# A macaron block on one core: turning-back weights folded into the scans' tables, and a first chunk that is turned raw

## The chip, the cores and the metric

The kernel runs on one core of a Trainium2 chip. The metric is the device time of one execution in microseconds (us); the time before is 613.13 us, the median of three runs (613.11 to 613.92). The engines are named as in the profile: PE (TensorE, matmul), PEld (its weight loads), DVE (VectorE), ACT (ScalarE), POOL (GpSimd) and SP (the engine that issues most DMAs).

## The reference

There are 4096 tokens of 256 numbers (`x`). Three steps follow each other, each added to `x`:

```python
x = x + 0.5 * ffn(layernorm(x))      # mixture of 8 experts, top-1, width 1024, gelu
x = x + ssm(layernorm(x))            # diagonal complex recurrence, 128 states
x = x + 0.5 * ffn(layernorm(x))      # the same experts again
# ssm: a = (1 + dt/2*A) / (1 - dt/2*A);  b = sqrt(dt) * B / (1 - dt/2*A)
#      h_t = a * h_(t-1) + b @ u_t     (complex);   y_t = Re(C @ h_t)
# layernorm without weights: (x - mean) / sqrt(var + 1e-5)
```

## The kernel before

**The two expert stages** (`ffn(1)`, `ffn(2)`) sort the tokens by expert and work through 39 tiles of up to 128 tokens. For each tile POOL gathers the rows with an indirect DMA, ACT normalises and later applies gelu, PE multiplies (product 1 at L1270, product 2 at L1292 to L1294), DVE splits numbers into two float16 parts (L950, L964, L967) and forms the result (L981, L984, with the row's mean and variance at L987 and L988), and POOL scatters the rows to DRAM (L430). PE paces these stages.

**The recurrence** lies between them and is the part that changes. The rows of `x` come back from DRAM in eight loads of 512 tokens (L367), which SP issues once every scatter of `ffn(1)` has landed. Each load is a chunk; a chunk has 512 columns, one for each token. The complex state is kept in a frame that turns with the phase of `a`, so that the scan needs only the modulus `rho`:

- ACT normalises the four row tiles of the chunk (`normalise`, L636), with `rs` (one over the deviation, POOL, L449 and L450) and `nb` (minus mean times `rs`: DVE L1113, POOL L452). PE transposes them (`turn_chunk`, L1359), ACT copies them out of PSUM (`turned`, L645), and PE multiplies them with B (`into_states`, L1372).
- DVE multiplies the result with `turn`, a table of cosines and sines (L1121), and runs two scans of 512 columns, real and imaginary, `h = rho * h + g` (L1124). It multiplies both with `back`, the table of the turning-back weights (L1133), and adds the halves (L1136): that is `hr`.
- POOL forms the start value of the next chunk's scans (`state`, L468 to L474).
- PE computes router scores from the rows (L1387, which must wait until DVE has emptied the same PSUM banks of the chunk before) and then `y` (`out_of_states`, L1404, which needs `hr`). DVE adds the scores (L1096 to L1099) and adds `y` to the rows (L1105); this is done for chunk c-1 in the body of chunk c.

Each engine's instructions stand in the order in which they are written. PE's body for chunk c is: into_states(c+1), turn_chunk(c+2), out_of_states(c). DVE's body is:

```python
mod(c)            # L1121, waits for into_states(c) and for state(c)
scans(c)          # L1124, two
logits_of(c-1); add_y(c-1)      # L1096 to L1105, wait for y(c-1)
                  # for c == 0: negative_means of the last batch of loads instead
back * zz         # L1133
hr(c)             # L1136
```

`BATCHES` says which loads are treated together for `rs` and `nb`; the last batch is loads 5 to 7, and `negative_means` for it (L1113) holds DVE until load 7 has landed. 48 products of identity matrices into an unused bank (`idle`, L1178) precede the first chunk on PE, and a few stand between its transposes.

**The tables** `turn` and `back` are built on DVE: `turn` by doubling (`double`, L778 to L781), the small sizes inside `ffn(1)`'s tile loop and the last three after its last tile, `back` by `readout` (L787, L788) after them. **After the recurrence** DVE picks the expert of each token (`route_choose`, L827 to L832), PE counts (L1220, L1221), DVE goes on with L845, and `ffn(2)` begins. **At the entry** PE transposes B, C and the biases (L1161 to L1165) before it turns the first rows; `COLUMNS` is an empty range, so `by_columns` is never true and its branches issue nothing.

## Time and profile before

| | |
|---|---|
| median of three runs | 613.13 us |
| the profiled execution's own time | 613.17 us |
| its span, first to last instruction | 611.4 us |
| mean granted TensorE clock | 0.926 |
| busy: PE, DVE, ACT, POOL | 551.8, 467.6, 409.8, 288.1 us |
| chain that ended last, by engine | PE 67%, DVE 11%, issue 6%, DMA 6%, SP's queue 4%, POOL 4%, ACT 1% |

The profile shows one execution. A timeline row has the start in us from the span's first instruction, the duration in us, the engine, the line, the operation and its operands as out<-in, and in brackets the idle time of the engine before it with what ended it. The chain of waits is followed back from the last instruction; its rows have start, duration and what the time went to. Instructions of one engine overlap a little, so that the distance between two starts is often shorter than the first one's duration. The granted clock is a share of the full 2.4 GHz; 0.50 is 1.2 GHz.

### The profile page before, as it was taken

The numbers are of one execution on the slowest core, as the hardware profiler recorded it, in microseconds if no ns is written. First come the engines' busy times: TensorE is split into PE (matmuls) and PEld (weight loads), VectorE is DVE, ScalarE is ACT, GpSimd is POOL, SyncE is SP. The second block draws the span as 40 slices with busy tenths as digits, with TensorE's granted clock in tenths as the row PEclk, the third lists the DMA queues.
The fourth block names the chain that finished last, engine by engine and source line by source line (L and its number), as shares of the span: only waits on it lengthen the run. The fifth ranks groups of instructions, "written<-read, shape, count | busy, mean of one in ns | idle before, by whom it ended". The sixth has DMA issues, their size and how long they took to land.

```text
span 611.4 us, 18700 instructions
## 1 busy us (share of the span) xinstructions
PE 551.8 (90%) x6548; PEld 508.6 (83%) x6548; DVE 467.6 (76%) x1007; ACT 409.8 (67%) x966; POOL 288.1 (47%) x326
## 2 busy tenths in 40 slices
PE   5992158999999999999989989699999999999996
PEld 5991047999999999999977767699999999999996
DVE  5789997888887788877749998666677666666674
ACT  3899977676667776676455662387766677766763
POOL 0025075655655555653245142655555555545532
PEclk9555569999999999999999996799999999999999
DMA  7999112211111121111081223111111112111210
GB/s 250 369 370 378 33 26 97 62 47 55 54 45 55 37 52 44 46 47 36 16 278 35 93 80 104 58 46 54 52 48 53 51 48 45 46 46 46 52 30 15
DMA packets 34873, 51.94 MB, mean 85 GB/s; under 512 B 6747, under 2 KB 27933, under 8 KB 34528
## 3 DMA queue, kind: packets, MB, share of 16 engines
q1 hardware_dynamic: 24800, 31.93, 15.3%
q0 software_dynamic: 9984, 18.83, 11.4%
q8 instruction: 56, 0.92, 0.6%
q14 instruction: 33, 0.27, 0.2%
HBM read 37.98 MB, written 14.59 MB: 86 GB/s over the span
## 4 chain that ended last, share of the span: by engine, by line
PE 67%; DVE 11%; issue 6%; DMA 6%; SPq 4%; POOL 4%; ACT 1%; POOLq 0%; DVEq 0%; ACTq 0%
PE banks L1270 30%; PE banks L1292 10%; PE banks L1293 10%; PE banks L1294 10%; DVE weights_arena L1124 3%; PE banks L1245 3%; DMA weights_arena<-L_attn_u 2%; PE banks L1200 2%; SPq L330 2%; DMA weights_arena<-x_after_ffn 2%; DVE weights_arena L1133 1%; POOL weights_arena L424 1%; DVE weights_arena L1121 1%; SPq L313 1%; DVE weights_arena L1105 1%
## 5 line engine op out<-in xcount | busy, mean ns | idle before, releaser
L617 ACT ACTIVATE weights_arena<-banks,b1t,inv 128x128 f32<-128x128 f32 (+7 forms) x624 | 220.1, 459 | 31.3 <-PE banks L1270 31.2
L1270 PE MATMUL banks<-weights_arena 128*128 128x128 f16 (+7 forms) x3744 | 207.0, 215 | 1.2 <-DVE weights_arena L950 1.1
L1270 PEld LDWEIGHTS banks<-weights_arena 128*128 x3744 | 199.9, 98 | 3.5 <-issue 2.5
L1292 PE MATMUL banks<-weights_arena 128*128 (+7 forms) x624 | 170.3, 273 | 0.2 <-issue 0.2
L1294 PE MATMUL banks<-weights_arena 128*128 (+7 forms) x624 | 170.2, 273 | 0.0
L1293 PE MATMUL banks<-weights_arena 128*128 (+7 forms) x624 | 170.2, 273 | 0.0
L964 DVE TENSOR_SCALAR weights_arena<-weights_arena,hscale 128x512 f16<-128x512 f32 (+5 forms) x156 | 74.7, 479 | 76.0 <-ACT weights_arena L617 75.2
L967 DVE SCALAR_TENSOR_TENSOR weights_arena<-weights_arena,hscale 128x512 f16<-128x512 f32 (+5 forms) x156 | 109.9, 704 | 5.6
L591 ACT ACTIVATE weights_arena<-banks,xscale 128x256 f16<-128x256 f32 (+7 forms) x78 | 35.5, 455 | 90.7 <-PE banks L1245 90.7
L424 POOL DMA_INDIRECT recf<-records,sorti x78 | 76.9, 986 | 23.8 <-issue 23.8
L430 POOL DMA_INDIRECT out<-weights_arena,sorti x39 | 39.5, 1014 | 78.4 <-DVE weights_arena L984 70.6
L430 POOL DMA_INDIRECT x_after_ffn<-weights_arena,sorti x39 | 39.9, 1024 | 77.0 <-DVE weights_arena L988 68.6
L1292 PEld LDWEIGHTS banks<-weights_arena 128*128 128x128 f16 (+7 forms) x624 | 62.3, 100 | 7.0 <-issue 0.7
L1294 PEld LDWEIGHTS banks<-weights_arena 128*128 128x128 f16 (+7 forms) x624 | 62.3, 100 | 6.5
L1293 PEld LDWEIGHTS banks<-weights_arena 128*128 128x128 f16 (+7 forms) x624 | 62.3, 100 | 5.7
L424 POOL DMA_INDIRECT weights_arena<-L_attn_u,sorti x39 | 46.2, 1184 | 29.0 <-DVE sorti L928 17.4
L575 ACT ACTIVATE weights_arena<-weights_arena,recf 128x256 f32<-128x256 f32 (+7 forms) x78 | 46.0, 590 | 8.8 <-DMA recf<-records,sorti 8.8
L981 DVE SCALAR_TENSOR_TENSOR weights_arena<-banks,inv,weights_arena 128x256 f32<-128x256 f32 (+7 forms) x78 | 37.6, 483 | 16.1 <-issue 5.9
L424 POOL DMA_INDIRECT weights_arena<-x_after_ssm,sorti x39 | 40.0, 1026 | 15.1 <-issue 11.6
L950 DVE SCALAR_TENSOR_TENSOR weights_arena<-banks,xscale,weights_arena 128x256 f16<-128x256 f32 (+7 forms) x78 | 35.6, 457 | 7.8 <-ACT weights_arena L591 7.0
L984 DVE SCALAR_TENSOR_TENSOR weights_arena<-weights_arena,recf 128x256 f32<-128x256 f32 (+7 forms) x78 | 37.8, 484 | 2.8
L729 DVE SCALAR_TENSOR_TENSOR weights_arena<-weights_arena,wscale 128x2048 f16<-128x2048 f32 x16 | 37.1, 2341 | 2.3 <-ACT weights_arena L516 2.3
(216 smaller groups left out, 639.1 us busy)
## 6 DMA issues: line engine op xcount, KB each, us to landing
weights_arena<-L_ffn_W SPq DMA_DIRECT2D x16, 1024.0 KB, 12.6
weights_arena<-x_after_ffn SPq DMA_DIRECT2D x8, 516.0 KB, 8.4
weights_arena<-L_attn_u SPq DMA_DIRECT2D x8, 512.0 KB, 10.8
x_after_ssm<-weights_arena SPq DMA_DIRECT2D x8, 512.0 KB, 2.9
weights_arena<-L_ffn_b SPq DMA_DIRECT2D x2, 1024.0 KB, 5.2
recf<-records,sorti POOLq DMA_INDIRECT x78, 2.5
weights_arena<-L_attn_u,sorti POOLq DMA_INDIRECT x39, 3.3
x_after_ffn<-weights_arena,sorti POOLq DMA_INDIRECT x39, 2.5
```

What stands on the lines that cost most here:

```text
L424: pool.indirect_dma_start(to, None, source, bass.IndirectOffsetOnAxis(ap=sorti[:, slot(q), index:index + 1].bitcast(U32), axis=0)).then_in ...
L430: pool.indirect_dma_start(dst, bass.IndirectOffsetOnAxis(ap=sorti[:, slot(q), 2:3].bitcast(U32), axis=0), og[q % 2] if ph == 1 else og[q % ...
L575: act.activation(xng[q % 2][0:w], xg[q % RING][0:w], ACT.Identity, bias=recf[0:w, q % RING, 0:1], scale=recf[0:w, q % RING, 1:2]).then_inc ...
L617: last = act.activation(hb[q % 2][:, f, 0:width(q)], src, ACT.Gelu, bias=b1t[:, bass.ds(e * FC + f, 1)], scale=inv1[:, bass.ds(e, 1)])
L964: dve.tensor_scalar(hs[q % 2][:, 0, f, of], hb[q % 2][:, f, of], sc, None, ALU.mult) \
L967: dve.scalar_tensor_tensor(hs[q % 2][:, 1, f, of], hb[q % 2][:, f, of], sc, hs[q % 2][:, 0, f, of], ALU.mult, ALU.subtract).then_inc(s["hs ...
L981: dve.scalar_tensor_tensor(o, acc, i2, b2b[0:w, bass.ds(e * D, D)], ALU.mult, ALU.add) \
L984: last = dve.scalar_tensor_tensor(o, o, recf[0:w, q % RING, 2:3], xg[q % RING][0:w], ALU.mult, ALU.add)
L1270: last = pe.matmul(acc[:, f * P:f * P + n_cols], weights[wpart * DC + d], xts[q % 2][:, xpart, d, 0:n_cols], start=(n == 0), stop=(n == 5))
L1292: pe.matmul(acc, hs[q % 2][:, 0, f, of], high, start=(f == 0), stop=False)
L1293: pe.matmul(acc, hs[q % 2][:, 0, f, of], low, start=False, stop=False)
L1294: last = pe.matmul(acc, hs[q % 2][:, 1, f, of], high, start=False, stop=(f == FC - 1))
```

## The change

`back` is no longer multiplied with the scans' result. Instead the weights are folded into the recurrence itself: `turn` is multiplied by them beforehand, and the scan's factor for column t becomes `rho * back[t] / back[t-1]`, a table that replaces the broadcast `rho`. The state that POOL carries over is divided by the last weight (`carry`). The product at L1133 and its tile `zb` go. This needs reciprocals of the weights, and weights near zero are replaced by a small number (`away_from_zero`). These tables are built in pieces behind the tiles of `ffn(1)`, one piece per tile; the rest follows the last tile.

Chunk 0 is no longer normalised: B's rows are made to sum to zero at the entry (three ACT instructions), which takes the place of subtracting the mean, and `1/deviation` is multiplied into chunk 0's `turn` table, spread over the partitions by four small products. PE turns chunk 0 straight from the loaded rows, behind 36 identity products instead of 48 and without any in between. `hr(c)` now comes ahead of `logits_of(c-1)` and `add_y(c-1)`, the batches are cut anew, and the dead `by_columns` code is taken out (not shown).

```diff
-        BATCHES = ((0, 1), (1, 3), (3, 5), (5, NC))
+        BATCHES = ((0, 1), (1, 2), (2, 4), (4, NC))
...
# POOL: inverse_deviations
+                if k == 0:
+                    pool.tensor_tensor(rs[:, of], var1[:, of], mhalf[:, of], ALU.pow).then_inc(s_nb, 1)
+                    pool.memset(sd[:, of], 1.0).then_inc(s_nb, 1)
+                    return
...
-                pool.tensor_tensor(ev[:, 18:19], zr, cl, ALU.mult)
+                pool.tensor_tensor(ev[:, 18:19], zr, carry[:, 0:1], ALU.mult)
...
# ACT
+            def centred_inputs():
+                act.wait_ge(par_in, 16 * NPAR)
+                act.activation(junk[:], braw, ACT.Copy, accum_out=bmean[:, 0:1]).then_inc(b_sum, 1)
+                act.wait_ge(b_sum, 1)
+                act.activation(bmean[:, 1:2], bmean[:, 0:1], ACT.Copy, scale=-1.0 / D).then_inc(b_sum, 1)
+                act.wait_ge(b_sum, 2)
+                act.activation(braw, braw, ACT.Identity, bias=bmean[:, 1:2]).then_inc(b_sum, 1)
...
-            normalise(0)
             turned(0)
             normalise(1)
...
# DVE: the tables
+            def away_from_zero(part, begin, end):
+                link(dve.tensor_tensor(tmp, weight, weight, ALU.mult))
+                link(dve.tensor_scalar(tmp, tmp, NEAR_ZERO ** 2, None, ALU.is_lt))
+                link(dve.scalar_tensor_tensor(weight, tmp, STAND_IN, weight, ALU.mult, ALU.add))
+            def inverse_of_both(begin, end):
+                link(dve.tensor_tensor(aa[:, 0, of], back[:, 0, of], back[:, 1, of], ALU.mult))
+                link(dve.reciprocal(aa[:, 0, of], aa[:, 0, of]))
+            def inverses(part):
+                link(dve.tensor_tensor(inverse[:, part, :], back[:, 1 - part, :], aa[:, 0, :], ALU.mult))
+            def carries():
+                dve.tensor_scalar(carry[:, 0:2], ends, turn[:, 0, last:CH], None, ALU.mult)
+                link(dve.tensor_scalar(carry[:, 2:4], ends, turn[:, 1, last:CH], None, ALU.mult))
+            def weighted_turn(part):
+                link(dve.tensor_tensor(turn[:, part, :], turn[:, part, :], back[:, part, :], ALU.mult))
+            def steps(part):
+                link(dve.scalar_tensor_tensor(back[:, part, 1:CH], back[:, part, 1:CH], rho[:],
+                                              inverse[:, part, 0:CH - 1], ALU.mult, ALU.mult))
+                link(dve.tensor_scalar(back[:, part, 0:1], back[:, part, 0:1], rho[:], None, ALU.mult))
+            def tables_after(q):
+                piece = CH // 4 * ((q - 15) // 2)
+                if 2 <= q < 8:
+                    double(1 << (q - 2))
+                elif q == 8:
+                    double(CH // 8)
+                elif q in (9, 10):
+                    double(CH // 4, CH // 8 * (q - 9), CH // 8 * (q - 8))
+                elif 11 <= q < 15:
+                    double(CH // 2, CH // 8 * (q - 11), CH // 8 * (q - 10))
+                elif 15 <= q < 23:
+                    readout((q - 15) % 2, piece, piece + CH // 4)
+                elif 23 <= q < 31:
+                    piece = CH // 4 * ((q - 23) // 2)
+                    away_from_zero((q - 23) % 2, piece, piece + CH // 4)
+                elif 31 <= q < NT - 1:
+                    inverse_of_both(CH // 8 * (q - 31), CH // 8 * (q - 30))
...
# DVE, ffn(1): after result(q) of each tile, and after the last tile
-                        if 4 <= q < 16 and q % 2 == 0:
-                            double(1 << (q // 2 - 2))
+                        tables_after(q)
                 if ph == 1:
-                    for n in (CH // 8, CH // 4, CH // 2):
-                        double(n)
                     dve.memset(state[:], 0.0)
-                    readout(0)
-                    readout(1)
+                    dve.memset(all_ones, 1.0)
+                    inverse_of_both(CH // 8 * (NT - 32), CH)
+                    inverses(0)
+                    inverses(1)
+                    carries()
+                    weighted_turn(0)
+                    weighted_turn(1)
+                    steps(0)
+                    steps(1)
...
# DVE: the chunks
-            for k in range(len(BATCHES) - 1):
-                negative_means(k)
+            def turn_by_rates():
+                dve.wait_ge(s_nb, 1)
+                for i in range(CT):
+                    dve.tensor_scalar(rate_rows[:, i, :], ident[:], rs[:, i:i + 1], None, ALU.mult).then_inc(s_rate, 1)
+                dve.wait_ge(s_rates, 1)
+                link(dve.tensor_tensor(zz, turn[:], both(bank[4]), ALU.mult))
+            turn_by_rates()
+            negative_means(1)
             for c in range(NC):
                 dve.wait_ge(s_g, c + 1)
                 if c >= 1:
+                    dve.wait_ge(s_hr, c)
                     dve.wait_ge(s_state, c)
-                dve.tensor_tensor(zz, turn[:], both(bank[2]), ALU.mult).then_inc(s_mod, 1)
+                dve.tensor_tensor(zz, turn[:] if c else zz, both(bank[2]), ALU.mult).then_inc(s_mod, 1)
+                if c == 0:
+                    negative_means(2)
                 dve.wait_ge(s_mod, c + 1)
                 for part_of in range(2):
-                    scan = dve.tensor_tensor_scan(zz[:, part_of, :], rho[:].to_broadcast([P, CH]), zz[:, part_of, :],
+                    scan = dve.tensor_tensor_scan(zz[:, part_of, :], back[:, part_of, :], zz[:, part_of, :],
                                                   state[:, part_of:part_of + 1], ALU.mult, ALU.add)
                 scan.then_inc(s_scan, 1)
+                if c >= 2:
+                    dve.wait_ge(s_y, c - 1)
+                dve.wait_ge(s_scan, c + 1)
+                dve.tensor_tensor(hr[c % 2], zz[:, 0, :], zz[:, 1, :], ALU.add).then_inc(s_hr, 1)
                 if c >= 1:
                     logits_of(c - 1)
                     add_y(c - 1)
                 else:
                     negative_means(len(BATCHES) - 1)
-                dve.wait_ge(s_scan, c + 1)
-                link(dve.tensor_tensor(zb, zz, back[:], ALU.mult))
-                if c >= 2:
-                    dve.wait_ge(s_y, c - 1)
-                dve.tensor_tensor(hr[c % 2], zb[:, 0, :], zb[:, 1, :], ALU.add).then_inc(s_hr, 1)
...
# PE: the entry (B is turned after C, once ACT has centred it)
+            pe.wait_ge(b_sum, 3)
...
# PE: chunk 0 from xs (loaded rows), no idle products in between
+                if c == 0:
+                    pe.wait_ge(s_load[0], 16)
...
+            def spread_rates():
+                for i in range(CT):
+                    pe.wait_ge(s_rate, i + 1)
+                    last = pe.matmul(bank[4][:, i * P:(i + 1) * P], all_ones, rate_rows[:, i, :], start=True, stop=True)
+                last.then_inc(s_rates, 1)
...
-            idle(48, bank[2])
+            idle(36, bank[2])
             turn_chunk(0)
+            spread_rates()
             into_states(0)
             turn_chunk(1)
```

## Rows read from the trace of the kernel before

**Rows 1.** Chain of waits in order of time: start, duration, what.
```profile
22.31 12.58 DMA weights_arena<-L_attn_u
...
311.66 9.64 DMA weights_arena<-x_after_ffn
...
323.39 1.22 DVE weights_arena L1121
...
365.32 1.23 DVE weights_arena L1121
...
378.08 0.43 DVE weights_arena L845
```

**Rows 2.** Timeline of DVE, one chunk of the recurrence.
```profile
330.37 1.21 DVE L1121 TENSOR_TENSOR weights_arena<-turn,banks 128x1024 f32<-128x1024 f32 x1
331.62 2.46 DVE L1124 TENSOR_TENSOR_SCAN weights_arena<-rho,state,weights_arena 128x512 f32<-128x512 f32 x2
...
334.37 1.22 DVE L1105 TENSOR_TENSOR weights_arena<-weights_arena,banks 128x1024 f32<-128x1024 f32 x1
335.50 1.22 DVE L1133 TENSOR_TENSOR weights_arena<-weights_arena,back 128x1024 f32<-128x1024 f32 x1
336.75 0.69 DVE L1136 TENSOR_TENSOR weights_arena<-weights_arena 128x512 f32<-128x512 f32 x1
337.36 1.21 DVE L1121 TENSOR_TENSOR weights_arena<-turn,banks 128x1024 f32<-128x1024 f32 x1
```

**Rows 3.** Timeline of PE, a stretch of the recurrence without a wait.
```profile
320.91 1.04 PE L1359 MATMUL banks<-ident,weights_arena 128*128 128x128 f32 x8
321.78 1.85 PE L1387 MATMUL banks<-wrc,weights_arena 128*128 128x8 f32 x16
...
325.41 1.88 PE L1372 MATMUL banks<-weights_arena,bt 128*128 128x512 f32 x4
327.13 1.04 PE L1359 MATMUL banks<-ident,weights_arena 128*128 128x128 f32 x8
```

**Rows 4.** Timeline of DVE, last tile of ffn(1) and waits for the loads.
```profile
301.22 0.47 DVE L981 SCALAR_TENSOR_TENSOR weights_arena<-banks,inv,weights_arena 16x256 f32<-16x256 f32 x1
...
309.66 0.20 DVE L1113 TENSOR_SCALAR nb<-weights_arena 128x4 f32<-128x4 f32 x1 [0.62 <-DMA weights_arena<-x_after_ffn]
...
321.43 0.17 DVE L1113 TENSOR_SCALAR nb<-weights_arena 128x12 f32<-128x12 f32 x1 [0.59 <-DMA weights_arena<-x_after_ffn]
```

**Rows 5.** Groups by line and shape: the two reciprocals nearest in size.
```profile
L722 DVE RECIPROCAL wscale<-bound 128x2 f32<-128x2 f32 x8 | 1.3, 166 | 0.3
...
L916 DVE RECIPROCAL records<-records 128x32 f32<-128x32 f32 x2 | 0.7, 356 | 0.1
```

**Rows 6.** Timeline of POOL: last scatter, deviations, one blocked instruction.
```profile
303.64 0.98 POOL L430 DMA_INDIRECT x_after_ffn<-weights_arena,sorti  x1 [0.57 <-issue]
...
309.98 1.04 POOL L450 TENSOR_TENSOR rs<-var,mhalf 128x4 f32<-128x4 f32 x1
...
321.62 1.16 POOL L473 TENSOR_TENSOR state<-ev 128x1 f32<-128x1 f32 x1
...
323.67 2.29 POOL L450 TENSOR_TENSOR rs<-var,mhalf 128x12 f32<-128x12 f32 x1
```

**Rows 7.** Timeline of PE: the identity products ahead of the first chunk.
```profile
300.66 10.98 PE L1178 MATMUL banks<-iota_r,ident 128*128 128x128 f32 x96
```

**Rows 8.** Timeline of DVE: picking the experts after the last chunk.
```profile
372.32 0.38 DVE L827 TENSOR_REDUCE weights_arena<-logits 128x28 f32<-128x224 f32 x1
...
376.15 0.19 DVE L831 TENSOR_TENSOR weights_arena<-rev,weights_arena 128x32 bf16<-128x32 f32 x1
```

**Rows 9.** Waits of DVE, 100 to 300 us: total, times, longest.
```profile
DVE weights_arena L964 <- ACT weights_arena L617: 22.9, 28, 3.8
```

**Rows 10.** Busy time by stretch (PE, PEld, DVE, ACT, POOL), then PEclk, DMA share, GB/s.
```profile
368.00:370.00 2.00, 2.00 (x12) 2.00 (x10) 1.97 (x5) 0.00 (x0) 0.00 (x0) 0.50 0.00 0
```

**Rows 11.** Timeline of PE: scores of the last chunk, at the lower clock.
```profile
367.88 3.42 PE L1387 MATMUL banks<-wrc,weights_arena 128*128 128x8 f32 x16
```

More of the change, by code:

```diff
@@ L181, in macaron @@
         xts = [view(10240 + k * 256, 2, DC, P, dt=F16) for k in range(2)]
-        outcols = [view(6912 + k * D, DC, P) for k in range(2)]
         xs = view(0, NJ, RW)
@@ L272, in width @@
             return P if slot(q) < NJ else STEP * (NT - slot(q))
-        def by_columns(q):
-            return q >= 0 and COLUMNS[0] <= slot(q) < COLUMNS[1]
-        def nth_by_columns(ph, q):
-            return (ph - 1) * (COLUMNS[1] - COLUMNS[0]) + sum(by_columns(k) for k in range(q + 1))
         def in_slot(k):
@@ L772, in rotation, with double @@
                 link(dve.tensor_scalar(turn[:, 1, 0:1], col(11), col(13), None, ALU.mult))
[L774 to L776 removed]
+            def double(n, begin=0, end=None):
+                end = n if end is None else end
+                c0, s0 = turn[:, 0, begin:end], turn[:, 1, begin:end]
                 cn, sn = turn[:, 0, n - 1:n], turn[:, 1, n - 1:n]
[L778 to L781 removed]
@@ L783, in readout @@
-            def readout(part):
-                col_a, col_b, how = (0, 1, ALU.subtract) if part == 0 else (1, 0, ALU.add)
-                tmp = aa[:, part, :]
-                link(dve.tensor_scalar(tmp, turn[:, col_b, :], col(15), None, ALU.mult))
-                link(dve.scalar_tensor_tensor(back[:, part, :], turn[:, col_a, :], col(14), tmp, ALU.mult, how))
+                dve.tensor_scalar(back[:, 0, begin:end], s0, sn, None, ALU.mult)
+                link(dve.tensor_scalar(back[:, 1, begin:end], c0, sn, None, ALU.mult))
@@ new lines, in double, with readout @@
+                dve.scalar_tensor_tensor(turn[:, 0, n + begin:n + end], c0, cn, back[:, 0, begin:end], ALU.mult, ALU.subtract)
+                link(dve.scalar_tensor_tensor(turn[:, 1, n + begin:n + end], s0, cn, back[:, 1, begin:end], ALU.mult, ALU.add))
+            def readout(part, begin, end):
+                of = slice(begin, end)
+                col_a, col_b, how = (0, 1, ALU.subtract) if part == 0 else (1, 0, ALU.add)
+                tmp = aa[:, part, of]
+                link(dve.tensor_scalar(tmp, turn[:, col_b, of], col(15), None, ALU.mult))
+                link(dve.scalar_tensor_tensor(back[:, part, of], turn[:, col_a, of], col(14), tmp, ALU.mult, how))
@@ L1003, in ffn @@
                         split_x(q + 2)
-                    if by_columns(q - 1):
-                        result(q - 1)
                     if q + 1 < NT:
```

96 lines of the change are left out of this document (32 added, 64 removed).

## The prediction

> **What bounds the kernel now.** The page's chain by engine comes first: PE has most of the end, but that is the two expert stages, which this change leaves as they are except for DVE work behind them. The chain in order of time shows the rest [rows 1]: at the entry a load of `u`, at the start of the recurrence the last load of `x`, then DVE lines alone, chunk after chunk, up to L845. From L1121 of the second chunk (323.39) to that of the eighth (365.32) are 41.93 us, six periods of 6.99.
>
> The timeline of DVE shows why [rows 2]: between two starts of L1121 (330.37 and 337.36) DVE has no gap. Read by starts: product 1.25, two scans with the small score instructions behind them 2.75, addition of `y` 1.13, back-product 1.25, `hr` 0.61. PE does its share of a chunk in 6.22 when nothing holds it, from one turn (320.91) to the next (327.13) [rows 3]: turn 0.87, scores and `y` 3.63, states 1.72. So DVE paces by 0.77 us a chunk, and PE stands right behind it.
>
> **The sum, part by part.** It is made against the profiled execution (613.17 us, 0.04 above the median).
>
> *Entry.* Three ACT instructions and a wait of PE now stand before B's transposes. ACT's are of 256 columns at most; even at the 1.25 of the 1024-column product [rows 2] they are under 4 us. The chain goes there through a load that takes 12.58 from 22.31 on [rows 1], which hangs on none of them: nothing, with 0 to 1 as bounds if that cover were thinner than it looks.
>
> *Tables behind the tiles of ffn(1).* A piece is two to four instructions, 0.6 to 1.0 us by the like of them in rows 2 (512 columns 0.6, less for 64 or 128). DVE waited 28 times for ACT in the steady part, 22.9 us in all, mean 0.82 [rows 9]; a piece lies in that wait. If that cover were gone, some 29 pieces would stick out by up to 0.2 each, and PE would have to need those operands at once. Nothing, bounds 0 and 1. The old `double` and `readout` after the last tile leave a place where DVE had to wait for the first load anyway (0.62) [rows 4].
>
> *The last piece delays the last tile.* With tile 37 done, DVE makes a 64-column piece (product, reciprocal) before result(38), which began at 301.22 [rows 4] and whose scatter began at 303.64 [rows 6]; the loads wait for that scatter. The reciprocal took 0.166 for 2 columns and 0.356 for 32 [rows 5], 0.0063 a column, so 0.56 for 64; with the product (0.28, of the size of the small instructions) 0.84. Bounds 0 (if the scatter were held by its own queue) and 1.5. I take 0.84: all eight loads come that much later, the last at 322.27 and not 321.43 [rows 4].
>
> The skill has a figure for this. By the Trainium skill, "VectorE: DVE Perf Modes", section "First the fixed hardware budget", the reciprocal is an iterative divide with a repeat count of 8; at the 0.96 GHz of its specifications that would be, as an estimate, 0.53 for the 64 columns beside a fixed part, some 0.1 later than by the rows. The sum goes by the rows.
>
> *Rest of the tables* after result(38): one piece, four products and two steps of 512 columns and small ones, 0.84 + 6 x 0.7 + 0.9, about 6 us from 303.7 to 309.7 (310.5 if each costs more). Then DVE waits for `rs` of chunk 0: load 0 at 310.5, POOL 0.3 and 1.04 [rows 6], 311.9. Covered by 1.4 to 2.
>
> *Chunk 0.* Identity products cost 0.114 an instruction [rows 7]; the twelve dropped end PE's block at 308.9, before the load. Turn 310.5 to 311.5, ACT's copy, in the meantime the four spreads (to 313.3) and DVE's product with the turn table (1.25, to 314.6), states to 315.1, L1121 to 316.3, scans 318.8, `hr` 319.5. Then `negative_means` of the last batch holds DVE until 322.27; the path before it has 2.8 to spare, which also covers the normalising of chunk 1, now behind `turn_by_rates` on DVE. **L1121 of chunk 1 starts at 322.35 against 323.39: -1.04.**
>
> *Chunks 1 to 7.* Without L1133 and its 1.13 to 1.25 DVE needs 5.85 a chunk. But PE needs 6.22. PE may start the scores of chunk 1 when `add_y(0)` is done, 322.35 + 1.25 + 2.4 + 0.61 + 0.4 + 1.13, say 328.3; with 3.63 its `y(1)` ends at 332.0. From there PE has no gap: four periods end `y(5)` at 356.9, states of chunk 7 at 358.6, and **L1121 of chunk 7 starts at 358.7 against 365.32. That is 36.3 and not 41.93: -5.6** for six periods, of which the first two still run at DVE's pace.
>
> *Tail.* From L1121 of chunk 7 to L845 it was 12.76 (365.32 to 378.08) [rows 1]. Now `hr(7)` comes ahead of `add_y(6)`, L1133 is gone: product 1.25, scans 2.45, `hr` 0.61, scores 0.4, addition 1.13 end at 364.55; the experts' choice took 4.02 from 372.32 to 376.34 [rows 8], and from there L845 started 1.74 later [rows 1, 8], counts on PE included. PE then still had identity products to finish; I take 1.2, an estimate: 369.8, so 11.1. Scores and `y(6)`, scores of chunk 7 and its identity products (3.63 + 1.8 + about 2.3, an estimate by the size of the `y` products) let PE be ready at 366.3, ahead of it. **-1.6.** In the run before PE did the scores of chunk 7 in 3.42 [rows 11] at a granted 0.50 [rows 10]; if it stands there again, PE is ready some 3 later and 0 to 1 of the 1.6 goes.
>
> Sum: -1.04 - 5.6 - 1.6 = -8.2; 0.3 of hand-over times between PE and DVE, five periods by some 0.05, are an estimate against it. 613.17 - 7.9 = **605.2 us**, a ratio of 0.987.
>
> *POOL, no term, but bounded.* The last batch has 16 columns: L450 took 1.04 for 4 and 2.29 for 12 [rows 6], so 2.9; with its neighbours 4 to 6.5 from 322.3, and the state for chunk 2 behind it at 327.3 to 329.9, needed at 328.3. PE reaches the states of chunk 3 only at 332, so 0 to 1.5.
>
> A row speaks for a collision: L473, one column, took 1.16 [rows 6] and lay within L1133 of chunk 0, which has two operands in SBUF. `hr`, which has moved to the place behind the scans, has two as well, so `state` would wait behind it: 0.61, and then some 1.0 for POOL's six small instructions (an estimate by L450's four columns), of the 2.14 from the scans' end to the next product. It fits by 0.5.
>
> **The rivals.**
>
> *DVE keeps the pace at 5.85.* If PE's share could shrink, by its wait-free 6.22 overlapping better when it is never held, six periods are 35.1: 604.0. Against it: the 6.22 are start to start already [rows 3]. 0.07.
>
> *The scan slows with a table.* No row has a scan whose factors are a full table; the present one is a broadcast. It takes 1.23 for 512 columns, twice what `hr` takes [rows 2]. At a third more for each column, 0.8 in a chunk, DVE is back at 6.65: -1.04 - 2 - 0.8, about 609.3. [...] Against it: the loop from one column to the next is the same. 0.06.
>
> *The clock, in part.* PE now has gaps around chunk 0 (308.9 to 310.5, 311.5 to 312.3, then between the steps up to 323) where identity products stood. If the clock falls to 0.50 there, as it did at 366 behind PE's gap in chunk 7, one chunk at the half clock costs up to 6, of which the wait for the last load takes 2 to 3: about 608. 0.12.
>
> *The clock, for long: slower than before.* The same place, but it doesn't come back while PE runs many short products: scores took 3.42 and not 1.8 there [rows 3, 11], a whole chunk about 12.5 and not 6.22. Each such chunk costs 6.3; from 1.3 chunks beyond the covered one the 7.9 are gone, three give 613.17 - 7.9 + 19 - 2.5, about 621. Against it: the products with 512 and 265 columns are in every chunk, with no gap between. The Trainium skill, "TensorE: Matmul & The Clock Gate", section "What's actually happening", says that idleness throttles this engine and activity releases it; by that rule the missing identity products invite the fall and the dense chunks end it, and no run here shows yet how soon. 0.06.
>
> *No change.* Were the loads the bound throughout, only the first term would stay. DVE's wait for loads ends at 321.43 [rows 4]. 0.03.
>
> **How the numbers follow.** My forecast has the remaining 0.66. The range takes the bounds of the unknown: down by the 0.84 and half of the PE margin, 603.6; up by POOL's 1.5 and the tail's 1, and to the partly throttled and the slow-scan case, 609.0. What a measurement of this kernel can tell is about 0.2%, 1.2 us. Faster by more than that: forecast, first three rivals and part of the rest, 0.91; within it 0.03; slower 0.06.
>
> **What would show it.** Right: L1133 missing; L1121 of chunk 1 near 322.4; the distances of L1121 growing from 5.9 to 6.2 or 6.3; waits of L1121 on the states (PE L1372), and none of PE on L1105 in the later chunks; last load about 0.8 later; PEclk 1.00 from 324 to 366. Wrong: a granted 0.50 within the chunks; scans over 1.3 each; PE's product 1 waiting for DVE L950 or L967 in ffn(1); DVE entering `turn_by_rates` after `rs` is there; L1121 waiting for POOL's state.

## The result, and the profile after

The changed kernel took 611.51 us (median of 20 runs, 608.50 to 615.36) against 613.71 (20 runs, 612.44 to 615.98): ratio 0.9956, interval 0.9943 to 0.9970. Two more sessions gave 0.9964 and 0.9957. So it is faster, by 0.4% and not by the 1.3% forecast; 605.2 and its whole range (603.6 to 609.0) lie below.

The executions of either kernel fall into two groups by the mean granted clock that each lists: 0.92 to 0.93 with medians of 612.78 (9, before, in the session of the first experiments) and 610.05 (9, after), 0.98 to 0.99 with 614.52 (8) and 611.95 (11). The profile of before is of the lower group, the first one after of the higher, the second and third after of the lower. In this table a stage is the distance between two starts, and the tiles of a feed-forward are counted from 0 to 38; "all edits" is the last but one experiment.

| stage, us | before | after, 1st | 2nd | 3rd | all edits |
|---|---|---|---|---|---|
| to the first product of ffn(1) | 87.69 | 89.51 | 87.99 | 87.75 | 89.00 |
| to that of tile 36 | 196.33 | 199.14 | 199.11 | 198.97 | 196.95 |
| to the product with the turn table, chunk 1 | 39.37 | 36.56 | 38.02 | 36.68 | 36.67 |
| to that of chunk 7 | 41.93 | 38.43 | 39.78 | 38.26 | 37.47 |
| to the counts (L845, now L901) | 12.76 | 11.20 | 11.19 | 11.19 | 11.18 |
| to the product of the odds (L838, now L894) | 9.13 | 9.99 | 9.14 | 9.98 | 9.14 |
| to the first product of tile 1 of ffn(2) | 13.31 | 14.15 | 15.85 | 14.53 | 13.42 |
| to the end of the span | 210.88 | 210.82 | 210.82 | 210.84 | 210.87 |

The recurrence did what was wanted. The timeline of DVE in the changed kernel, against [rows 2] (product with the turn table, `hr`, addition of `y`, next product; the back-product is gone):

```profile
331.12 1.22 DVE L1185 TENSOR_TENSOR weights_arena<-turn,banks 128x1024 f32<-128x1024 f32 x1
332.38 2.46 DVE L1190 TENSOR_TENSOR_SCAN weights_arena<-back,state,weights_arena 128x512 f32<-128x512 f32 x2
334.94 0.70 DVE L1196 TENSOR_TENSOR weights_arena<-weights_arena 128x512 f32<-128x512 f32 x1
335.97 1.21 DVE L1160 TENSOR_TENSOR weights_arena<-weights_arena,banks 128x1024 f32<-128x1024 f32 x1
337.29 1.22 DVE L1185 TENSOR_TENSOR weights_arena<-turn,banks 128x1024 f32<-128x1024 f32 x1
```

PE sets the pace now, without a gap, as [rows 3] had it; its timeline has the scores of two chunks 6.17 apart:

```profile
331.79 1.85 PE L1429 MATMUL banks<-wrc,weights_arena 128*128 128x8 f32 x16
...
337.96 1.85 PE L1429 MATMUL banks<-wrc,weights_arena 128*128 128x8 f32 x16
```

Three places gave back most of what this won. First, ffn(1): the timelines of DVE and POOL, from one piece of 64 columns to the next. The piece starts at 148.63 and again at 154.56: 5.93 a tile where PE needs 5.52, and the scalings (L1018) take 0.72 and 0.56. An issue of a DMA by POOL ends within each of them.

```profile
148.63 0.22 DVE L779 TENSOR_SCALAR back<-turn 128x64 f32<-128x64 f32 x1
...
149.67 0.48 DVE L1006 SCALAR_TENSOR_TENSOR weights_arena<-banks,xscale,weights_arena 128x256 f16<-128x256 f32 x1
150.07 0.72 DVE L1018 TENSOR_SCALAR weights_arena<-weights_arena,hscale 128x512 f16<-128x512 f32 x1
...
151.49 0.56 DVE L1018 TENSOR_SCALAR weights_arena<-weights_arena,hscale 128x512 f16<-128x512 f32 x1
...
154.56 0.22 DVE L779 TENSOR_SCALAR back<-turn 128x64 f32<-128x64 f32 x1
```

```profile
149.53 1.01 POOL L427 DMA_INDIRECT x_after_ffn<-weights_arena,sorti  x1 [1.70 <-DVE weights_arena L1042]
150.84 0.98 POOL L421 DMA_INDIRECT weights_arena<-L_attn_u,sorti  x1 [0.30 <-issue]
```

The cover is used up: among the groups of DVE from 100 to 310 us, the scaling waited 20.8 for ACT in all in the kernel before (first row) and waits 3.6 in the changed one.

```profile
L964 DVE TENSOR_SCALAR weights_arena<-weights_arena,hscale 128x512 f16<-128x512 f32 x62 | 31.5, 508 | 20.9 <-ACT weights_arena L617 20.8
L1018 DVE TENSOR_SCALAR weights_arena<-weights_arena,hscale 128x512 f16<-128x512 f32 x62 | 32.0, 516 | 3.7 <-ACT weights_arena L620 3.6
```

PE pays twice: its tiles 14 to 17 take 1.3 longer together than in the kernel before, and the small tiles 18 and 33, in whose shorter time DVE cannot catch up, 0.8 and 0.7 (timeline of PE, the first product of the tile behind each of the two):

```profile
197.03 0.34 PE L1337 MATMUL banks<-weights_arena 128*128 128x128 f16 x3 [0.60 <-DVE weights_arena L1006]
...
277.43 0.34 PE L1337 MATMUL banks<-weights_arena 128*128 128x128 f16 x3 [0.55 <-DVE weights_arena L1006]
```

Second, the last chunk. In POOL's timeline `second_norm` of the first sixteen columns (L458 to L460) stands ahead of the state of chunk 6, and in DVE's the last product waits for that state:

```profile
357.33 1.00 POOL L458 TENSOR_SCALAR m<-m 128x16 f32<-128x16 f32 x1 [2.44 <-ACT banks L660]
358.41 3.80 POOL L459 TENSOR_TENSOR records<-m,mhalf 128x16 f32<-128x16 f32 x1
...
363.32 0.19 POOL L474 TENSOR_TENSOR state<-ev 128x1 f32<-128x1 f32 x1
```

```profile
363.64 1.22 DVE L1185 TENSOR_TENSOR weights_arena<-turn,banks 128x1024 f32<-128x1024 f32 x1 [1.80 <-POOL state L474]
```

Third, the stretch behind the counts. PE made the last `y` at half clock, 3.62 (1.89 in the kernel before), and DVE's product of the odds waited 1.21 for the norm that hangs on it. Then the store of the records took 2.6 from issue to landing and no longer 1.5. The timelines of PE and DVE, and the DMA view of 386.21 to 391.21 (GB/s in 40 slices; queue, packets, MB, share; issue, KB, us to landing):

```profile
375.38 3.62 PE L1446 MATMUL banks<-ct,weights_arena 128*128 128x256 f32 x8
```

```profile
384.83 0.43 DVE L894 TENSOR_TENSOR weights_arena<-weights_arena,records 128x256 f32<-128x256 f32 x1 [1.21 <-POOL records L460]
```

```profile
GB/s 0 0 0 0 0 0 0 0 0 0 131 0 0 0 53 258 168 12 0 0 8 8 4 12 0 0 0 0 0 0 0 164 164 164 229 262 66 0 0 0
...
q8 instruction: 1, 0.02, 1.5%
...
records<-records SPq DMA_DIRECT2D x1, 64.0 KB, 2.6
```

The slice with 131 GB/s, just ahead of the store, is the one packet of the instruction queue; the last packets of the store trail 0.4 to 0.8 us behind the others.

### The profile page after: what moved, and what is told of

It is laid out like the page before. It is cut to its first block, busy times and chain, and to the rows that moved or that the text cites. A ratio compares the mean times of both kernels' runs of the same rounds, so it can differ in the third digit from the quotient of the medians.

```text
span 609.8 us, 18742 instructions
## 1 busy us (share of the span) xinstructions
PE 550.4 (90%) x6518; PEld 505.6 (83%) x6518; DVE 479.6 (79%) x1082; ACT 410.0 (67%) x966; POOL 287.5 (47%) x325
## 4 chain that ended last, share of the span: by engine, by line
PE 71%; DVE 10%; issue 6%; POOL 4%; DMA 3%; ACT 3%; DVEq 1%; SPq 0%; ACTq 0%; POOLq 0%
PE banks L1337 27%; PE banks L1359 10%; PE banks L1361 9%; PE banks L1360 9%; PE banks L1267 4%; PE banks L1312 2%; PE banks L1239 2%; PE banks L1446 2%; DVE weights_arena L1018 2%; DVE weights_arena L1021 1%; PE banks L1414 1%; PE banks L1429 1%; POOL weights_arena L421 1%; DMA recf<-records,sorti 1%; DVE weights_arena L1038 1%
## 5 line engine op out<-in xcount | busy, mean ns | idle before, releaser
L1018 DVE TENSOR_SCALAR weights_arena<-weights_arena,hscale 128x512 f16<-128x512 f32 (+5 forms) x156 | 74.7, 479 | 57.1 <-ACT weights_arena L620 56.2
L1006 DVE SCALAR_TENSOR_TENSOR weights_arena<-banks,xscale,weights_arena 128x256 f16<-128x256 f32 (+7 forms) x78 | 35.6, 457 | 12.5 <-ACT weights_arena L601 7.8
```

Of the source, the lines that this page charges most:

```text
L1018: dve.tensor_scalar(hs[q % 2][:, 0, f, of], hb[q % 2][:, f, of], sc, None, ALU.mult) \
```

## The experiments

Medians of before in the three sessions: 613.71, 614.19 and 613.44. All edits are to the changed kernel.

**B turned later** (`e1_entry`).

```
-            pe.wait_ge(b_sum, 3)
-            for c in range(DC): pe.transpose(bank[4] ..., braw ...)
...
                 if c == 0:
+                    pe.wait_ge(b_sum, 3)
+                    for d in range(DC): pe.transpose(bank[7] ..., braw ...)
```

> The changed kernel, with the turning of B taken out of the entry's start: the two transposes of B and their copy come after the second chunk's turn. Theory 1 (the centring of B on ScalarE holds TensorE's first products back, and TensorE paces the entry): the first turn of a chunk starts at about 8.2 us instead of 9.15, the two transposes come back later at half clock for 0.4, the last scores end 0.4 to 0.9 earlier, and the time is 610.6 to 611.1 us; if the stretch of full clock that the entry of before had comes back with it, up to 1.8 less, 609.7. Theory 2 (the loads pace the entry, so its start is covered): the last scores end where they did within 0.2, and the time stays at 611.5.

610.19 us (12 runs), 1.3 less; but 8 of the 12 are of the lower group and 9 of the 20 of the changed kernel, and within the groups (609.90 and 611.79) it is 0.15 less. PE is through with the parameters earlier, and then waits for the load of `u` (timeline of PE):

```profile
7.01 1.02 PE L1229 MATMUL banks<-wr,weights_arena 128*128 128x8 f32 x4
8.88 1.33 PE L1236 MATMUL banks<-ident,weights_arena 128*128 128x128 f32 x5 [0.85 <-DMA weights_arena<-L_attn_u]
```

The loads cover the centring: theory 2.

**Norm behind the last state** (`e2_norm`).

```
-                if c == NC - 3:
+                if c == NC - 2:
                     pool.wait_ge(s_sq, NC // 2)
                     second_norm(slice(0, NJ // 2))
```

> The changed kernel, with GpSimd's norm of the first sixteen columns put behind the last state instead of ahead of it. Theory 1 (the state of chunk 6 waits behind this norm for 1.8 us on the path): the last chunk's turn-forward starts at about 361.85 us instead of 363.64 in the profile, and the time is 1.8 less, 609.7 us. Theory 2 (TensorE's period or the tail's own norm takes the gain back, because the norm now lies in the tail ahead of the last batch): the last chunk starts earlier, but the last rows' deviation comes no earlier, and the time falls by 0.5 or less, 611.0 or more.

609.90 us (6 runs), 1.6 less. From chunk 1's product to chunk 7's it took 36.71 and not 38.43. In its timelines of POOL and DVE the norm follows the state, and the last product stands 6.17 behind the one before it (355.95):

```profile
361.03 0.19 POOL L474 TENSOR_TENSOR state<-ev 128x1 f32<-128x1 f32 x1
361.31 0.21 POOL L458 TENSOR_SCALAR m<-m 128x16 f32<-128x16 f32 x1
```

```profile
362.12 1.22 DVE L1185 TENSOR_TENSOR weights_arena<-turn,banks 128x1024 f32<-128x1024 f32 x1
```

Theory 1, with its size.

**Small doublings** (`e3_doubles`).

```
-                if 2 <= q < 8: double(1 << (q - 2))
...
+                if 3 <= q < 7: double(CH // 4, CH // 16 * (q - 3), CH // 16 * (q - 2))
+                elif 7 <= q < 15: double(CH // 2, CH // 16 * (q - 7), CH // 16 * (q - 6))
...
             weight_scales(0)
+            for n in (1, 2, 4): double(n)
```

(those of 8 to 64 behind the entry's chunk 5 and a `low_part`)

> The changed kernel, with the doublings of the angle table up to 64 columns moved to VectorE's waits in the entry, and the two last doublings in pieces of 32 columns instead of 64 behind the tiles. Theory 1 (VectorE is the bound of seven tiles of ffn(1) at 5.92 us each, because a 64-column piece does not fit, and the first small tile pays again): TensorE's tiles 14 to 20 run at 5.52 and the small one at 4.6, 2.1 us less by tile 20, 2.1 to 3.0 less by the last tile, time 608.5 to 609.4 us. Theory 2 (what is slow there is VectorE's scaling beside GpSimd's gathers, 0.72 instead of 0.48 us, whatever the piece's size): the long scalings stay in as many tiles, and the time stays within 0.5 of 611.5.

610.28 us (6 runs), 1.2 less. From the first product to that of tile 36 it took 196.95, against 199.0 to 199.1 and 196.33 before: 2.1 of the 2.7 come back. In the like stretch of DVE the scalings are 0.47 and 0.48 again, and the pieces 5.50 apart:

```profile
148.08 0.21 DVE L779 TENSOR_SCALAR back<-turn 128x32 f32<-128x32 f32 x1
...
149.43 0.47 DVE L1014 TENSOR_SCALAR weights_arena<-weights_arena,hscale 128x512 f16<-128x512 f32 x1
...
150.61 0.48 DVE L1014 TENSOR_SCALAR weights_arena<-weights_arena,hscale 128x512 f16<-128x512 f32 x1
...
153.58 0.21 DVE L779 TENSOR_SCALAR back<-turn 128x32 f32<-128x32 f32 x1
```

Theory 1 in ffn(1), but with most of its size from the scalings: a piece now takes 0.95 to the next instruction of the loop and not 1.04, and the two scalings 0.33 less. Theory 2 is out, for they did not stay long. The time fell by less than the stage, because chunk 1's product stood 7.4 behind chunk 0's; in this profile it waited 1.27 for PE, whose states of chunk 1 took 3.55 at half clock and not 1.98.

**The three together** (`e4_three`).

> The three edits together: B turned later, the norm of the first half behind the last state, the doublings out of the tiles or in pieces of 32 columns. If the three losses are separate terms of one sum: 0.4 to 0.9, 1.8 and 2.1 to 3.0, together 4.3 to 5.7 less, 605.8 to 607.2 us. If one of them only stood in front of another wait, less than the sum of what the three single edits give: 608 to 609.

609.10 us (6 runs), 2.4 less, and 1.2 to 1.3 within the groups: less than the sum, the second outcome. In the profile the edits gained 2.7 up to tile 36 and 0.9 at the odds, but other waits took it back. One is VectorE's wait for the last load (timeline of DVE; PE had chunk 1's states ready at 322.4), another chunk 3's product, 7.47 behind chunk 2's in a stretch where the clock had fallen:

```profile
323.85 0.18 DVE L1169 TENSOR_SCALAR nb<-weights_arena 128x16 f32<-128x16 f32 x1 [2.81 <-DMA weights_arena<-x_after_ffn]
```

**The changed kernel and the kernel before, again** (`a0_again`, `b0_again`, `a0_third`).

> The changed kernel as it is, for a second profile and more times. Its times so far fall into two groups by the mean granted clock that each execution lists: 0.92 to 0.93 with a median of 610.05 us (9) and 0.98 to 0.99 with 611.95 (11); those of the kernel before do too, 612.78 (9) and 614.52 (8). The two profiles compared so far are one of each group. Theory 1 (the 1.8 us that the entry seemed to lose belong to the group and not to the change): a profile of the first group has the first product of ffn(1) at 87.7 to 88.0 us, as before, one of the second at 89.2 to 89.9. Theory 2 (the centring of B costs them): 89.2 or later in either group.

> The kernel before as it is, for a second profile. Theory 1 (two groups by the mean granted clock, whichever kernel): at a mean clock of 0.98 to 0.99 the first product of ffn(1) starts at 89.2 to 89.9 us and the time is 613.7 to 615.8; at 0.92 to 0.93 it starts at 87.7 again, which tells nothing new. Theory 2 (the entry of before never loses them): 87.7 at either clock.

> The changed kernel as it is, beside the filled ones on one chip, and for a third profile. Its median so far is 611.5 and 612.3 us. If the fall of the clock at the recurrence's start is a matter of the execution and not of the group by mean clock, its chunk 1 stands 6.1 us behind chunk 0 in some profiles (the first) and 7.6 in others (the second), and nothing between but where the fall begins later.

612.26 (12 runs), 613.04 (one) and 609.96 us (12). All three profiles came from the lower group. The first product of ffn(1) starts at 87.99 and 87.75 in the changed kernel, at 87.58 in the kernel before: the 1.8 belonged to the group. Of the 23 executions of the changed kernel in the lower group 16 took 608.5 to 610.5 us and 7 took 613.2 to 613.8; the second profile (613.74) is one of the 7. It showed something new, at the start of the recurrence (busy time by stretch of PE, PEld, DVE, ACT, POOL, then granted clock, DMA share, GB/s; timelines of PE and DVE):

```profile
314.00:318.00 4.00, 2.88 (x12) 1.57 (x12) 2.79 (x7) 1.36 (x3) 2.10 (x8) 1.00 1.09 358
318.00:322.00 4.00, 2.41 (x9) 1.30 (x10) 3.89 (x5) 3.47 (x8) 3.84 (x5) 0.80 1.11 356
322.00:326.00 4.00, 4.00 (x10) 2.02 (x9) 1.05 (x2) 1.21 (x3) 1.89 (x7) 0.50 0.13 39
```

```profile
321.31 3.78 PE L1414 MATMUL banks<-weights_arena,bt 128*128 128x512 f32 x4 [1.16 <-ACT weights_arena L646]
```

```profile
324.71 0.18 DVE L1168 TENSOR_SCALAR nb<-weights_arena 128x16 f32<-128x16 f32 x1 [2.79 <-DMA weights_arena<-x_after_ffn]
325.12 1.22 DVE L1185 TENSOR_TENSOR weights_arena<-turn,banks 128x1024 f32<-128x1024 f32 x1 [0.23 <-PE banks L1414]
```

Behind PE's gaps the clock falls to 0.50, and the states of chunk 1 take 3.78 instead of 1.98; chunk 1's product stands 7.63 behind chunk 0's, chunk 2's 7.26 behind that. In the first and third profiles, with gaps as large, it stayed at 1.00. But the clock is not the main cause at chunk 1: of its 7.63, the row of `nb` shows that DVE waited for the last load until 324.71, 17.9 us behind the start of the last scatter, where the first profile has 16.7:

```profile
325.07 0.17 DVE L1168 TENSOR_SCALAR nb<-weights_arena 128x16 f32<-128x16 f32 x1 [1.51 <-DMA weights_arena<-x_after_ffn]
```

The late load is worth some 1.2 there and the clock 0.3 (the wait of 0.23 for PE behind it). At chunk 2 the clock costs 1.3. Why the load comes late stands in the last section.

**Last loads off chunk 1** (`e5_loads`: the three edits, and this).

```
-                if c == 0:
+                if c == 1:
                     inverse_deviations(len(BATCHES) - 1)
...
+                if c == 1:
+                    negative_means(len(BATCHES) - 1)
                 if c >= 1:
                     logits_of(c - 1)
                     add_y(c - 1)
-                else:
-                    negative_means(len(BATCHES) - 1)
```

> The kernel with the three edits (B turned later, the norm behind the last state, small doublings), and with the wait for the last four loads taken out of the way of chunk 1: VectorE's means of chunks 4 to 7 and GpSimd's deviations of them come one chunk later. Theory 1 (what the doublings gave back was lost again at VectorE's wait for the last load, 2.81 us ahead of chunk 1's turn-forward in that kernel's profile): that turn-forward starts 5.4 to 6.1 us after chunk 0's instead of 7.39, the chunks behind it keep TensorE's 6.17, and the time falls by 1.3 to 3.3 from 609.1, to 605.8 to 607.8 us. Theory 2 (the loads are needed just as early by ScalarE's normalised rows, or GpSimd's late deviations hold chunk 4 back): the wait moves on to another engine, and the time stays within 0.5 of 609.1.

608.93 us (6 runs): within 0.5, the second outcome, but not for the second reason. The wait for the load is gone; in this profile the clock had fallen instead (0.57 in 318 to 322), and the same product waited for PE (timelines of PE and DVE):

```profile
318.80 3.54 PE L1415 MATMUL banks<-weights_arena,bt 128*128 128x512 f32 x4 [1.16 <-ACT weights_arena L646]
```

```profile
322.38 1.22 DVE L1186 TENSOR_TENSOR weights_arena<-turn,banks 128x1024 f32<-128x1024 f32 x1 [2.96 <-PE banks L1415]
```

**The fold alone** (`e6_fold_only`).

```
+            normalise(0)
             turned(0)
...
-            idle(36, bank[2])
+            idle(48, bank[2])
             turn_chunk(0)
-            spread_rates()
```

> The changed kernel with the fold of the weights into the scans' tables kept, and chunk 0 normalised by ScalarE again, behind 48 identity products, as in the kernel before. Theory 1 (raw rows brought chunk 0's turn-forward from 13.5 to 10.75 us behind the last scatter's start, and the last load's wait then let 2.9 through to chunk 1's): chunk 1's turn-forward comes 2.0 to 2.6 later than in the changed kernel, 18.8 to 19.5 behind that scatter, the periods stay at 6.17, and the time is 613.5 to 614.1 us. Theory 2 (the last load sets chunk 1's start in either form): 16.8 to 17.5 behind it, and the time stays within 0.7 of 611.5.

612.31 us (12 runs) beside 612.26 for the changed kernel in that session. Chunk 0's product came 2.7 later behind the first product of tile 36 (33.17 against 30.4), but chunk 1's only 5.47 behind it, 18.9 behind the last scatter: theory 1's stage with theory 2's time. So raw rows bring chunk 0 forward as they should. That the medians are equal is in part the mixture, 8 of 12 runs in the lower group here and 5 of 12 there; within the groups the fold alone is 0.9 and 0.5 slower (611.40 and 612.91 against 610.51 and 612.38). Another part is masked at the store of the records, which took 1.5 here and 2.5 to 2.8 in the changed kernel in that and the next session.

**Gaps filled** (`e7_filled`).

```
             turn_chunk(0)
+            idle(3, bank[3])
             spread_rates()
             into_states(0)
+            idle(3, bank[3])
             turn_chunk(1)
+            idle(4, bank[3])
...
+                    if c == 1 and i + 1 < CT:
+                        idle(1, bank[3])
```

> The changed kernel with thirteen identity products put into TensorE's gaps at the recurrence's start (three behind chunk 0's turn, three behind its product, one between each two rows of chunk 1's turn, four behind it). Theory 1 (the gaps that raw rows and fewer identity products left let the granted clock fall to 0.50 there in a part of the executions; that cost 1.5 us at chunk 1's turn-forward and 1.3 at chunk 2's in the second profile of the changed kernel): the clock stays at 1.00 from 314 to 334 us, chunk 1's turn-forward comes 6.0 to 6.3 us behind chunk 0's and chunk 2's 5.9 to 6.2 behind that, and the median falls by 0.7 to 2 from that of the changed kernel in the same session, about 612. Theory 2 (the fall follows from something else, and the fillers only stand in the way): the start takes as long or 0.2 to 0.9 longer, and the median stays or rises.

610.08 us (9 runs) beside 609.96 for the changed kernel: no gain. The clock stayed at 1.00 up to 330, but there the last load held DVE (2.70), PE stood idle behind that, and the clock fell then, 0.77 in 330 to 334. The product of chunk 1 stood 7.28 behind chunk 0's. Neither theory: two limits lie side by side there, the load's wait and the clock, and taking away one leaves the other. The fillers also changed the load: it landed 17.8 behind the last scatter, 1.1 later than in the third profile of the changed kernel. Against that profile the stages up to chunk 7 lose 1.1 and 1.5, and the odds and the start of ffn(2) gain 0.9 and 1.2. The gain at the start of ffn(2) comes with the store of the records. The DMA view of this kernel around it has no packet of the instruction queue, and 1.5:

```profile
GB/s 0 0 0 0 0 0 0 0 0 0 0 0 0 0 49 266 197 12 0 0 0 0 0 0 0 0 0 0 0 0 0 164 229 197 262 197 0 0 0 0
...
records<-records SPq DMA_DIRECT2D x1, 64.0 KB, 1.5
```

**All edits** (`e8_all`: B later, norm, doublings, loads, fillers).

> The kernel of the four edits (B later, norm behind the last state, small doublings, the last four loads' means one chunk later) with the same thirteen identity products at the recurrence's start. By theory 1 of the filled kernel: chunk 1's turn-forward 5.4 to 6.1 us behind chunk 0's instead of 7.40, the rest as it was, and a median of 606.5 to 608.0 us against 608.9. By theory 2: 608.9 or more.

605.03 us (5 runs, 604.72 to 606.49), ratio to before 0.9859 (0.9836 to 0.9881): below the expected range, and below both kernels. Chunk 1's product stands 5.84 behind chunk 0's, as theory 1 had it. The start by stretch:

```profile
314.00:318.00 4.00, 3.80 (x22) 2.68 (x22) 3.01 (x6) 1.36 (x4) 1.32 (x3) 1.00 1.09 352
318.00:322.00 4.00, 3.73 (x25) 2.79 (x23) 3.23 (x5) 2.65 (x6) 3.77 (x8) 1.00 1.01 323
```

Against the kernel without fillers (`e5_loads`), stage by stage: from chunk 0's product to chunk 2's 12.47 for 13.57, and from the odds to tile 1 of ffn(2) 13.42 for 16.14 (there the store took 2.8, and PE, idle for 4.16, made the first tile's products at half clock, 2.68 for 1.57). Together 3.8 less. The expectation had the 1.1; the 2.7 at the start of ffn(2) it had not, so that the extra gain is luck as far as theory 1 goes. Up to tile 36 it has 1.7 more, as a profile of the upper group beside one of the lower, so that the spans differ by 2.0; the medians differ by 3.9, those of the lower group by 4.0, of which 0.75 may be the sessions' (614.19 and 613.44 for the kernel before).

**Fillers in the tail too** (`e9_tail`: three, four and six identity products behind the last scores, ahead of the counts and behind the sorted rows).

> The kernel before in this list with fillers in the tail too: three identity products behind the last chunk's scores, four ahead of the routing's counts, six behind the sorted rows ahead of the second feed-forward's first tile. Theory 1 (the clock of the tail falls by the same gaps): the last product y takes 1.9 us instead of 3.0 to 3.6, the first product of the second feed-forward 1.6 instead of 2.7 to 3.0, and the median is 0.5 to 1.5 below that kernel's. Theory 2 (the tail's clock falls all the same, and fillers at half clock stand on the path): the same or up to 1.5 more.

605.62 us (6 runs): no gain, theory 2's time with theory 1's clock. The last `y` does take 1.89 (timeline of PE), but the odds come 9.13 behind the counts with it and 9.14 without: DVE's own chain lasts as long.

```profile
371.41 1.89 PE L1454 MATMUL banks<-ct,weights_arena 128*128 128x256 f32 x8
```

## Why the prediction was wrong, step by step

The sum was -7.9; the third profile, of the same group as before's, has -3.2 (611.4 to 608.2 in span).

*Entry: nothing.* Right: 0.1 to 0.4.

*Tables behind the tiles, "Nothing, bounds 0 and 1".* Wrong, and the largest miss: 2.6 to 2.8. The step that failed is "a piece lies in that wait": it set a mean wait of 0.82 [rows 9] against the piece's instructions alone. From its start to the next instruction of the loop a 64-column piece takes 1.04, and it shifts the two scalings to where issues of POOL end within them, which costs 0.32 more a tile. So DVE needed 5.9 in each of seven tiles, and a tile without the 0.32 would have taken 5.6. Nor does the bound of 1 follow from the 29 pieces by 0.2 that stand beside it. Smaller pieces brought 2.1 back. By the Trainium skill, "Trainium Architecture — The Big Picture", section "What this means for kernel authors", VectorE and GpSimd share one port pair of SBUF under an exclusive lock. A scaling that loses time beside POOL is in line with it, but 41 of the 62 scalings of the first profile lay wholly within an issue of POOL and took 0.47 to 0.48, so that it is this lock is not shown.

*Last piece, 0.84.* Wrong, 0.1: from tile 36's first product to the last scatter 19.72 against 19.62 (19.30 in the second profile of before). The reciprocal took 0.55 where 0.56 was forecast, but result(38) waited for PE anyway. The figure of the Trainium skill ("VectorE: DVE Perf Modes", section "First, the fixed hardware budget"), as the estimate had it, would be some 0.1 more than the trace.

*Chunk 0, -1.04.* The path was right: in the first and third profiles the product with the turn table of chunk 1 comes right behind the last load. Without the 0.84 the forecast is -1.9. It was -2.8 and -2.7 in these two, whose last load landed 1 us sooner behind the last scatter than before's, and -1.35 in the second, where it landed as late as before's. This 1 us is luck as far as the prediction goes; the last section shows what it followed.

*Chunks 1 to 7, -5.6.* The pace was right, 6.17 for 6.22. But -3.5 to -3.7 came of it at full clock. "POOL, no term" looked at the last batch alone and not at the norm that POOL makes between two states: 1.8 at the last chunk, and with it moved the six periods took 36.71, -5.2. The collision of `state` with `hr` came as sized: POOL's L469 takes 0.64 beside `hr` and 0.18 else, and the pace stayed PE's.

*Tail, -1.6.* Right: 11.19 for 12.76.

*Behind the counts.* There was no step for it, and this is a fault of the sum: it ended at L845. The norm that waits for the last `y` cost 0.85 in two of three profiles, the start of ffn(2) 0.8 to 2.5.

*Rivals.* The scans with a table take 2.46 for two, no more than before. "The clock, in part" came true in some executions; in the second profile it cost 0.3 at chunk 1 and 1.3 at chunk 2, and 0.50 stands in ffn(2)'s start too. In the prediction the rule of the Trainium skill ("TensorE: Matmul & The Clock Gate", section "What's actually happening") stood for it, that idleness throttles TensorE and activity releases it; the second profile agrees (0.50 behind PE's gaps, 1.00 again once PE ran without one), while the first and third show that such gaps need not bring the fall.

Three of the signs of being wrong came: product 1 waiting for DVE's split (L950, now L1006), the product with the turn table waiting for POOL's state, and in the second profile 0.50 within the chunks.

By terms, third profile against forecast: tables +2.6, chunk 1 earlier -1.65, norm ahead of the state +1.9, odds +0.85, start of ffn(2) +1.2, hand-overs that did not come -0.3: 4.6 of the 4.7 missing. With these places mended, the last loads' wait moved and the gaps filled, the kernel runs in 605.0. That this is close to the 605.2 of the forecast is chance: it took five edits that the sum does not have.

What stays open: why an execution falls into one group or the other at the entry; which of the thirteen fillers matter; which engine's code the instruction packet brings; why the clock falls in some executions and not in others.

## What to carry to other kernels

Work put "behind" an engine's wait is to be priced tile by tile, from its start to the next instruction, with what it is shifted against, and at the smallest tile; a mean wait hides both. When an engine is relieved, read every queue that feeds it, here POOL's order between two states, and carry the sum to the end of the program, past the last line that was changed. Where one edit gives nothing, two limits may stand side by side: the loads' wait and the clock each hid the gain of mending the other. And where executions fall into groups, compare group with group: the 1.3 of turning B later and the equal medians of the fold alone were in part a matter of how many runs of each group they held.

## What the runs showed of the hardware

**A DMA beside a 16 KB packet on the instruction queue lands late.** Such a packet takes 0.9 to 1.3 us. A store of 64 KB landed in 1.5 us in the six profiles with no such packet (0.02 MB in the view) from 1 us ahead of its issue to 4 us behind, and in 2.3 to 2.8 in the eight with one. The loads of `x` mostly land 1.5 us apart; in each of the nine profiles with a packet ahead of the last load's end, one load landed 2.6 to 3.0 behind the one before it, and the last landed 17.7 to 18.0 behind the start of the last scatter. In the other five it landed at 16.5 to 16.7. The DMA views around the last load's end in the second profile of the changed kernel (packet within the load, last packets trailing) and in the first (packet behind it):

```profile
GB/s 347 347 363 330 347 372 338 347 372 338 461 363 306 256 272 157 91 25 17 0 8 8 8 17 8 17 17 25 25 0 0 0 0 0 0 0 0 0 0 0
...
q8 instruction: 1, 0.02, 1.5%
```

```profile
GB/s 338 363 330 355 372 330 355 355 347 355 355 322 380 347 305 198 165 140 25 17 131 0 0 0 0 0 0 0 0 0 0 0 0 0 0 0 0 0 0 0
...
q8 instruction: 1, 0.02, 1.4%
```

Where it falls went with the number of TensorE instructions. In all eight profiles with 36 identity products at the recurrence's start and no fillers it came 15.0 to 16.5 us behind the last scatter's start, and another at the store. In all six with more of them (48, or 36 and the fillers) it came at 8.2 to 10.4, ahead of the last load's end, and none at the store. Within one kernel it still moved by over 1 us from profile to profile, which decided whether the last load came early. Only `e7_filled` changes that count and nothing else.

**A scaling on DVE is slow where an issue of POOL ends within it.** Of the 62 scalings of 128x512 in ffn(1), first profile of the changed kernel, 16 have the end of a DMA issue of POOL in their first 0.48 us; they took 0.55 to 0.72. The other 46, of which 41 lie wholly within an issue, took 0.47 to 0.49. In the kernel before it was 12 of 13 against 1 of 49.

POOL's power of 16 columns took 3.80 at one place and 2.91 when moved by 3 us; what it collides with was not tried.

The two groups by mean clock come from the entry. There the first profile of the changed kernel reads a granted 1.00 from 10 to 50 us, and that of before 0.76 from 10 to 20 and 0.50 from there. But the turns of a chunk and its scores have the durations of half clock in the former throughout, and those of full clock in one stretch of the latter (timelines of PE in the changed kernel and in the kernel before):

```profile
16.73 1.95 PE L1239 MATMUL banks<-ident,weights_arena 128*128 128x128 f32 x8
18.47 3.42 PE L1267 MATMUL banks<-wrc,weights_arena 128*128 128x8 f32 x16
```

```profile
12.16 1.93 PE L1200 MATMUL banks<-wrc,weights_arena 128*128 128x8 f32 x16
13.94 1.07 PE L1172 MATMUL banks<-ident,weights_arena 128*128 128x128 f32 x8
```

So the group with the higher mean is the slower, 1.7 to 1.9 us by the medians, and in the entry the durations have to be read and not the clock.
